# A graph convolution and a routed expert layer on one core: one-hots, row loads, ranks and last stores rearranged

### What is the reference?

```python
def reference(x, src, dst, edge_weight, ...):
    x = x + gnn(layernorm(x), W, bias, src, dst, edge_weight)
    x = x + ffn(layernorm(x)[None], ...)[0]
    return x

def gnn(x, W, bias, edge_row, edge_col, edge_val):       # 3125 nodes, 53125 edges, 256 -> 256
    h = x @ W
    msgs = h[edge_col] * edge_val[:, None]
    return segment_sum(msgs, edge_row, num_segments=3125) + bias

def ffn(x, ...):                 # 3125 tokens, 4 experts, 4 heads; 32768 edges and one loop a node
    h = (x_flat @ W_gat).reshape(M, HEADS, NUM_EXPERTS)
    e = leaky_relu(a_src[src] + a_dst[dst], negative_slope=0.2)
    ee = exp(e - segment_max(e, dst)[dst])
    alpha = ee / (segment_sum(ee, dst)[dst] + 1e-16)
    agg = segment_sum(h[src] * alpha[:, :, None], dst).reshape(M, 16) + b_gat
    scores = layernorm(agg, ln_gamma, ln_beta).reshape(M, HEADS, NUM_EXPERTS).mean(1)
    topk_s, topk_i = top_k(scores, 2)
    w = softmax(topk_s)
    for ei in range(4):
        g = where(topk_i == ei, w, 0.0).sum(-1)
        hh = gelu(x @ W1[ei] + b1[ei], approximate=False)     # 256 -> 512
        out = out + g[..., None] * (hh @ W2[ei] + b2[ei])     # 512 -> 256
    return out
```

### What does the change do?

- Of the 18 lane one-hots of a sort turn, ScalarE makes 12; VectorE makes the other six in one comparison, in pairs, from a 16-bit copy of the lanes, behind a wait for the counting two turns back.
- Six loads of expert rows, which followed the last gathered block, now wait, with those that follow them, for the stored sums and the transposed edge columns.
- ScalarE's order at the scores: the second part's exponential comes after one tile's diagonals instead of two, its root before the first combined tile is copied instead of after the second, its gate exponential after the third instead of the fourth. It waits for the second part's gates ahead of the last two copies.
- The ranks come from three wide comparisons, three additions and three subtractions, with four constants, instead of six times a comparison, an addition and a subtraction.
- TensorE runs 18 matmuls of 512 columns, whose results nobody reads, once the first part's variance is there.
- The stores of VectorE's 12 tiles go out from GpSimd's queue, TensorE's 13 stay with SyncE.

```diff
--- before.py
+++ after.py
@@ -113,10 +113,11 @@
     FIRST_AT = 40
     Y_EARLY, Y_GT, DIAGS = 1, 7, 4
     NODE_PARTS = (range(0, 13), range(13, NT))
-    PE_TILES = [t for t in NODE_PARTS[0]]
+    PE_TILES = [t for t in range(len(NODE_PARTS[0]) + 0)]
     DVE_TILES = [t for t in range(NT) if t not in PE_TILES]
     B2_ROWS = 68
     T5 = 5
+    LANES_DVE = 6
     TWICE = 64
     STATS_DVE = 9
     SPOTS_FIRST, SPOTS_STEP = 5, 6
@@ -251,6 +252,7 @@
         tmp1, n_ = part(region, n_, [C1], I32)
         lo2, n_ = part(region, n_ranked, [C2T])
         hi2, n_ = part(region, n_, [C2T])
+        lo2_h, n_ = part(region, n_, [C2T], F16)
         assert n_ <= n_tiled
         val2, n_ = part(region, n_, [C2T + LOOPS * U2])
         pos2, n_ = part(region, n_sorting, [C2T])
@@ -329,7 +331,9 @@
         S1, _ = part(big_m, n_, [U, P])
         cnt = [part(big_m, i * NT * NG, [NT, NG])[0] for i in range(6)]
         cnt_i, _ = part(big_m, 6 * NT * NG, [NT, NG], I32)
-        ol1, _ = part(big_m, 0, [2, CG, P], BF16)
+        ol1, n_ = part(big_m, 0, [2, CG - LANES_DVE, P], BF16)
+        ol1_pairs, _ = part(big_m, n_, [2, LANES_DVE * P], BF16)
+        ol1_pairs = ol1_pairs.rearrange("p s (h l e) -> p s h l e", l=P, e=2)
         by_g = [part(big_g, i * NT * NG, [NG, NT])[0] for i in range(3)]
         key2 = sb("key2", [P, C2], I32)
         src2 = sb("src2", [P, C2], I32)
@@ -416,7 +420,7 @@
             up_mm up_free down_mm down_taken y_ready
             cols_ready cols_T across_ready across_T carried exp_in exp_out to_node_ready carry_mm carry_copied
             sums_ready sums_sent var_c std_c wexp_in wexp_out
-            gate_ready diag_ready combined_mm out_by_act out_by_dve out_sent b2_ready""".split()
+            gate_ready diag_ready combined_mm out_by_act out_by_dve out_sent rows_sent b2_ready""".split()
         S = {n: sem(n) for n in names}
         h_sent = [sem(f"h_sent{u}") for u in range(T5)]
         gathered = [sem(f"gathered{u}") for u in range(U)]
@@ -503,24 +507,18 @@
                 sp.wait_ge(y_stored[s], 16 * (EX // 2) * (NBLK + 1))
             sp.wait_ge(S["down_mm"], 2 * TB + EX * (NBLK * TB + 1))
             sp.wait_ge(gat_in[len(ENDS) - 1], 16 * (ENDS[-1] - ENDS[-2]))
-            for t in range(Y_EARLY, Y_EARLY + 6):
-                load_y(t)
             sp.wait_ge(S["sums_sent"], 16 * len(ENDS))
             sp.wait_ge(S["cols_T"], 1)
-            for t in range(Y_EARLY + 6, Y_EARLY + 14 + Y_GT):
+            for t in range(Y_EARLY, Y_EARLY + 14 + Y_GT):
                 load_y(t)
             sp.wait_ge(S["carried"], 1)
             for t in range(Y_EARLY + 14 + Y_GT, NT):
                 load_y(t)
 
-            for t in range(NT):
-                if t in PE_TILES:
-                    sp.wait_ge(S["out_by_act"], PE_TILES.index(t) + 1)
-                else:
-                    sp.wait_ge(S["out_by_dve"], DVE_TILES.index(t) + 1)
-                rows = P if t < NT - 1 else N_LAST
-                sp.dma_start(out[t * P:t * P + rows, :], xs[0:rows, t, :]).then_inc(S["out_sent"], 16)
-            sp.wait_ge(S["out_sent"], 16 * NT)
+            for n, t in enumerate(PE_TILES):
+                sp.wait_ge(S["out_by_act"], n + 1)
+                sp.dma_start(out[t * P:(t + 1) * P, :], xs[:, t, :]).then_inc(S["out_sent"], 16)
+            sp.wait_ge(S["out_sent"], 16 * len(PE_TILES))
 
 
         @block.gpsimd
@@ -618,6 +616,11 @@
             for t in range(NT):
                 pool.indirect_dma_start(node_sums[:, t, :], None, sums_dram,
                                         bass.IndirectOffsetOnAxis(ap=endpos[:, t:t + 1], axis=0)).then_inc(sums_in[int(t in NODE_PARTS[1])], 16)
+            for n, t in enumerate(DVE_TILES):
+                pool.wait_ge(S["out_by_dve"], n + 1)
+                rows = P if t < NT - 1 else N_LAST
+                pool.dma_start(out[t * P:t * P + rows, :], xs[0:rows, t, :]).then_inc(S["rows_sent"], 16)
+            pool.wait_ge(S["rows_sent"], 16 * len(DVE_TILES))
 
 
         def ln_a_act(act):
@@ -738,7 +741,7 @@
 
             def squares(g, side):
 
-                for u in range(CG):
+                for u in range(CG - LANES_DVE):
                     last = nc.scalar.activation(ol1[:, side, u, :], iota16[:, 0:P], ACT.Square, scale=-1.0, bias=lo2[:, ds(g * CG + u, 1)])
                 last.then_inc(S["squares_ready"], 1)
 
@@ -908,15 +911,17 @@
                 act.wait_ge(y_stored[s], 16 * (EX // 2) * (NBLK + 1))
             act.wait_ge(S["gate_ready"], 1)
             gate_diagonals(0)
+            joined_exp(1)
             gate_diagonals(1)
-            joined_exp(1)
             for n in range(2, len(PE_TILES) + 1):
+                if n == len(NODE_PARTS[0]):
+                    act.wait_ge(S["gate_ready"], 2)
                 if n < len(PE_TILES):
                     gate_diagonals(n)
+                if n == 2:
+                    score_root(1)
                 combined_leaves(n - 2)
-                if n == 3:
-                    score_root(1)
-                if n == 5:
+                if n == 4:
                     gate_exp(1)
             combined_leaves(len(PE_TILES) - 1)
 
@@ -1064,7 +1069,9 @@
                 pe.wait_ge(S["ol_ready"], g + 1)
                 pe.wait_ge(S["cnt_copied"], g + 1)
                 for u in range(CG):
-                    last = nc.tensor.matmul(bank[0][:, u * NT:(u + 1) * NT], ol1[:, side, u, :],
+                    by_dve = u - (CG - LANES_DVE)
+                    lanes = ol1[:, side, u, :] if by_dve < 0 else ol1_pairs[:, side, by_dve // 2, :, by_dve % 2]
+                    last = nc.tensor.matmul(bank[0][:, u * NT:(u + 1) * NT], lanes,
                                             OH[:, ds(g * CG + u, 1), :].rearrange("p a t -> p (a t)"), start=True, stop=True)
                 last.then_inc(S["cnt_mm"], 1)
 
@@ -1222,6 +1229,11 @@
                                             start=True, stop=True)
                 last.then_inc(S["carry_mm"], 1)
 
+            pe.wait_ge(S["var_c"], 1)
+            for n in range(18):
+                last = nc.tensor.matmul(bank[7][:, 0:512], ident_h[:, :], iota16[:, :], start=True, stop=True)
+            last.then_inc(S["warm_mm"], 1)
+            pe.wait_ge(S["warm_mm"], 2)
             for n, t in enumerate(PE_TILES):
                 pe.wait_ge(y_loaded[t // 2], 16 * min(2, NT - t // 2 * 2))
                 pe.wait_ge(S["diag_ready"], n + 1)
@@ -1366,6 +1378,7 @@
             steps.mark(V.tensor_copy(lo2[:, 0:C2], key2[:, :]))
             steps.done(V.tensor_copy(hi2[:, 0:C2], key_tile))
             steps.done(V.tensor_scalar(keyc2[:, 0:C2], hi2[:, 0:C2], float(P), MIDDLE, ALU.mult, ALU.subtract))
+            steps.mark(V.tensor_copy(lo2_h, lo2))
             steps.done(V.tensor_tensor(keyc2[:, 0:C2], keyc2[:, 0:C2], lo2[:, 0:C2], ALU.add))
             dve.nop().then_inc(S["keys_ready"], 1)
             dve.wait_ge(S["geq_mm"], 1)
@@ -1407,6 +1420,11 @@
                     last = V.tensor_tensor(pay_oh[:, v, :].rearrange("p (h l e) -> p h l e", l=L, e=2), shaped(ochunk, L),
                                            spread(pay16[:, v, col], L), ALU.mult)
                 last.then_inc(S["hots_ready"], 1)
+                if g >= 2:
+                    dve.wait_ge(S["cnt_mm"], g)
+                V.tensor_tensor(ol1_pairs[:, side, :, :, :], iota2[:, :, :].unsqueeze(1).to_broadcast([P, LANES_DVE // 2, P, 2]),
+                                lo2_h[:, (g + 1) * CG - LANES_DVE:(g + 1) * CG].rearrange("p (h e) -> p h e", e=2).unsqueeze(2).to_broadcast([P, LANES_DVE // 2, P, 2]),
+                                ALU.is_equal)
                 V.tensor_tensor(OH[:, g * CG:(g + 1) * CG, :], iota16[:, 0:NT].unsqueeze(1).to_broadcast([P, CG, NT]),
                                 hi2[:, g * CG:(g + 1) * CG].unsqueeze(2).to_broadcast([P, CG, NT]), ALU.is_equal).then_inc(S["tile_hots_ready"], 1)
 
@@ -1747,14 +1765,17 @@
                 steps.done(V.tensor_tensor(row_of, row_of, row(1), ALU.add))
 
                 steps.done(V.tensor_reduce(score.rearrange("p e t -> p t e"), row_of.rearrange("p t (h e) -> p t e h", e=EX), AX, ALU.add))
-                steps.mark(V.memset(rank, 0.0))
+                for a in range(EX):
+                    steps.mark(V.memset(rank[:, a, :], float(EX - 1 - a)))
                 steps.done(V.tensor_scalar(score, score, 1.0 / HEADS, None, ALU.mult))
-                for a in range(EX):
-                    for b in range(a + 1, EX):
-                        steps.done(V.tensor_tensor(small[:, 0, :], score[:, a, :], score[:, b, :], ALU.is_ge))
-                        steps.mark(V.tensor_tensor(rank[:, b, :], rank[:, b, :], small[:, 0, :], ALU.add))
-                        steps.mark(V.scalar_tensor_tensor(rank[:, a, :], rank[:, a, :], 1.0, small[:, 0, :], ALU.add, ALU.subtract))
-                        steps.wait()
```

(8 more changed lines are left out.)

### What does the profiler show before the change?

The page is one execution under the profiler, slowest core; times in us unless marked ns, Lnnn a source line. Parts: engine busy times, 40 slices in busy tenths (PEclk is TensorE's granted clock), DMA queues, the critical chain, the costliest instruction groups (busy, mean ns, idle before and its releaser), DMA issues.

```text
span 1301.3 us, 21831 instructions
## 1 busy us (share of the span) xinstructions
PE 1054.1 (81%) x4641; PEld 703.4 (54%) x4641; DVE 782.9 (60%) x2600; ACT 801.3 (62%) x1935; POOL 768.7 (59%) x816
## 2 busy tenths in 40 slices
PE   3988989468888888677666776999999999999326
PEld 1465555246667666444333443756666675668325
DVE  6799987678877777787787775901020303104457
ACT  5499999726776666599988894733332424333134
POOL 3260000647777777777777775177777777778440
PEclk9898888758877787788999888999999999999568
DMA  4020000325655555333333335412111211212942
GB/s 141 33 75 1 0 0 0 124 58 177 201 174 177 177 181 171 105 105 105 105 105 105 105 104 77 142 27 75 42 42 42 58 42 41 57 42 52 357 159 91
DMA packets 73336, 126.15 MB, mean 97 GB/s; under 512 B 20700, under 2 KB 51234, under 8 KB 73298
## 3 DMA queue, kind: packets, MB, share of 16 engines
q0 software_dynamic: 31728, 64.95, 19.3%
q1 hardware_dynamic: 38428, 57.60, 12.9%
q10 hardware_dynamic: 3142, 3.20, 0.7%
HBM read 102.19 MB, written 23.49 MB: 97 GB/s over the span
## 4 chain that ended last, share of the span: by engine, by line
POOL 26%; PE 22%; DMA 19%; issue 14%; DVE 9%; ACT 8%; ACTq 1%; DVEq 1%; SPq 0%; POOLq 0%
POOL big_g L607 21%; DMA big_m<-h_rows,region 17%; PE bank L1104 9%; POOL big_m L593 3%; PE bank L1045 2%; PE bank L1137 2%; ACT big_m L742 2%; PE bank L1067 2%; PE bank L938 2%; ACT big_g L769 1%; DVE big_g L1497 1%; DVE xs L1446 1%; ACT big_m L754 1%; POOL big_m L619 1%; PE bank L1111 1%
## 5 line engine op out<-in xcount | busy, mean ns | idle before, releaser
L593 POOL DMA_INDIRECT big_m<-h_rows,region x440 | 421.3, 957 | 291.7 <-issue 204.0
L1104 PE MATMUL bank<-big_m 128*128 128x256 f32 x880 | 324.5, 489 | 132.4 <-DMA big_m<-h_rows,region 97.8
L607 POOL DMA_INDIRECT big_g<-gat_rows,src_sorted x281 | 280.3, 997 | 120.7 <-issue 85.3
L1104 PEld LDWEIGHTS bank<-big_m 128*128 128x128 f32 x880 | 181.2, 236 | 250.0 <-DVE xs L1446 107.3
L1446 DVE TENSOR_TENSOR xs<-xs,bank 128x256 f32 x440 | 182.8, 415 | 122.9 <-PE bank L1104 97.0
L1180 PE MATMUL bank<-big_w,big_h 128*128 128x256 f32 x800 | 186.8, 381 | 0.6 <-ACT big_y L841 0.6
L1171 PE MATMUL bank<-big_t,big_w 128*128 (+1 forms) x448 | 175.8, 548 | 1.3 <-DVEq L1609 0.8
L1180 PEld LDWEIGHTS bank<-big_w,big_h 128*128 128x128 f32 x800 | 146.5, 191 | 35.0 <-issue 9.6
L1171 PEld LDWEIGHTS bank<-big_t,big_w 128*128 128x128 f32 x448 | 79.3, 191 | 87.2 <-issue 82.7
L832 ACT ACTIVATE big_h<-bank,b_sb 128x512 f32<-128x512 f32 (+1 forms) x112 | 69.8, 632 | 89.5 <-PE bank L1171 88.3
L841 ACT ACTIVATE big_y<-bank 128x256 f32<-128x256 f32 x100 | 38.1, 383 | 138.0 <-PE bank L1182 138.0
(11 more groups left out here) (383 smaller groups left out, 1532.6 us busy)
## 6 DMA issues: line engine op xcount, KB each, us to landing
big_t<-gat_key_rows SPq DMA_DIRECT2D x24, 768.0 KB, 4.5
expert_rows<-big_y SPq DMA_DIRECT2D x24, 512.0 KB, 2.9
big_m<-h_rows,region POOLq DMA_INDIRECT x440, 2.8
big_g<-gat_rows,src_sorted POOLq DMA_INDIRECT x281, 2.4
big_w<-in_L_ffn_W SPq DMA_DIRECT2D x8, 512.0 KB, 7.4
big_g<-expert_rows SPq DMA_DIRECT2D x7, 512.0 KB, 14.2
h_rows<-big_y SPq DMA_DIRECT2D x25, 128.0 KB, 1.7
xs<-in_x ACTq DMA_DIRECT2D x1, 3072.0 KB
```

The costliest lines, as they stand in the source:

```text
L593: pool.indirect_dma_start(rows[:, k % slots, :], None, table, bass.IndirectOffsetOnAxis(ap=numbers[:, k:k + 1], axis=0)).then_inc(landed[k ...
L607: pool.indirect_dma_start(GT[:, k, :], None, gat_dram, bass.IndirectOffsetOnAxis(ap=src_sorted[:, k:k + 1], axis=0)).then_inc(gat_in[sum(k ...
L1104: nc.tensor.matmul(agg_bank(u), S1[:, u, :], msgs[:, u, :], start=True, stop=True).then_inc(S["slots_free"], 1)
```

### How long did it take before?

| | |
|---|---|
| median of 3 runs | 1308.36 us (1306.1 to 1308.88) |
| the profiled execution | 1303.06 us, its span 1301.3 us |
| busy PE / DVE / ACT / POOL | 1054.1 / 782.9 / 801.3 / 768.7 us |
| granted TensorE clock, mean | 0.879 of full speed |
| ScalarE's squares of the sort, line 742 | 288 in all, 85.8 us busy |
| expert rows loaded back in the tail | 24 loads of 512 KB |
| stores of rows at the end, line 522 | 25 |

### What happened to the run time?

The edit saved 1.5% of the run time.

The changed kernel takes 1289.02 us (median of 4 runs, 1288.21 to 1290.36) against 1308.62 us: a ratio of 0.9854, with a 95% interval of 0.9837 to 0.9871. That is 19.6 us less (17 to 21 us), where 13.9 us had been forecast; it lies at the low edge of the range.

What follows compares the result with a forecast made beforehand. It took VectorE to set the sort's turn and its chain to set the tail. Sort 1.5, held loads 4, ranks 2.6, waits 3.1 and queues 2.7 make 13.9 us: 1308.4 becomes 1294.5 us, between 1289 and 1301 us.

Steps and rivals of the forecast that it cites:

- The sort: Counting sort, 16 turns: moving six squares from ScalarE makes VectorE set the turn, saving 1.5 us in all.
- the tail: After the gathers: said to give most, through held loads 4 us, ranks 2.6, waits 3.1 and two queues 2.7.
- The new turn: Counting sort: VectorE, not ScalarE, sets the turn, near 9.0 us.
- The price of the comparison: VectorE in the sort: one added comparison of 768 elements costs about 0.5 us a turn.
- Holding the six loads of expert rows: Last store of sums, 7.54 us beside these loads: with them held the queue empties sooner, saving 4 us.
- a way to the other side: Slower case, 1312 us, chance 0.02: comparison adds 8 us, held loads delay node gathers, TensorE stalls and ends last.
- The ranks: Two score passes: 18 small operations shrink to about nine, saving 1.3 us in each pass, 2.6 us.
- The two waits for ScalarE in the second pass: VectorE waits 2.10 us for the exponential, 2.18 us for the root; new order gives back 1.2 and 1.9 us.
- Two queues for the last rows: Stores at the end: with two queues the last row leaves at once after VectorE's combination, saving about 2.7 us.
- The warm-up matmuls: TensorE ahead of the combination: its warm-up lies beside VectorE's chain; no saving was counted.

### Why the time fell, and where the prediction was right and wrong

The kernel became 19.6 us faster (1308.6 to 1289.0 us). The largest cause is the sort: six of 18 one-hots moved from ScalarE to VectorE, and the sort's result is there 9.4 us sooner (225.3 instead of 234.7 us). With this part alone the kernel took 1297.3 us against 1306.0 us, 8.7 us less. The rest comes from the tail: expert rows loaded later, shorter ranks, and two waits for ScalarE that nearly vanish. The forecast of 13.9 us had the direction right, and the size of the largest part wrong. That its sum came near is partly luck: in the two traces the sort gave 7.9 us more than was counted, and the tail 6.8 us instead of 12.4 us.

- **The sort was put at 1.5 us, and gave 9.4 us.** The prediction said that VectorE would take over as the engine that holds the turn, and it did: before, TensorE waited 11.8 us for ScalarE and VectorE 10.3 us for TensorE; after, ScalarE waits 30.0 us. It mis-sized both turns. The pace before was read from two turns (17.8 us, so 8.9 us a turn), where twelve turns average 9.11 us. The new turn was put at 9.0 us by adding the new comparison to listed durations and idle time. In the traces listed durations overlap: from start to start VectorE's turn without a wait was 8.20 us (202.94 to 211.14 us), the comparison adds 0.46 us, and the turn measured 8.66 us. The small difference of two nearly equal numbers, times 13 turns, was the whole term: by counting matmuls 13 turns are 7.9 us shorter (102.28 to 221.36 us before, 100.08 to 211.30 us after). The 2.2 us by which these begin sooner come on top; 0.7 us go at the sort's end. Of the 2.2 us, 0.8 us were there before the sort began, where nothing was changed (ScalarE's first square starts at 85.03 instead of 85.83 us), and the rest comes from the two turns of one-hots with which ScalarE opens the sort, which the prediction left out.
- **That VectorE holds the sort was shown by moving fewer.** With two one-hots on VectorE instead of six, its turn fell to 8.39 us, the gathers began at 222.7 us, 3.1 us sooner than with six, and the kernel took 1292.3 us against 1305.3 us.
- The price of the comparison was right, about 0.5 us. The Trainium skill, VectorE: DVE Perf Modes, in its section on the TRN2 errata, gives for such an operation 58 cycles and the elements divided by the mode's factor, at 0.96 GHz. For 768 elements at a factor of 2 that is an estimate of 0.46 us, and of 0.19 us for two one-hots (256 elements); the turns here grew by 0.46 and 0.19 us over 8.20 us, so this case agrees.
- **Holding the six loads of expert rows was put at 4 us.** The two profiles show 3.0 us. Alone the held loads gave 5.6 us (1300.4 against 1306.0 us), and the time from the issue of the last store of sums to the first gather behind it fell from 7.8 to 2.5 us. The mechanism was right: the loads filled the DMA engines (a share of 1.03 and 417 GB/s from 1214 to 1222 us, the store being issued at 1214.7 us) while the chain waited for that small store. That the later loads would be free, because the combination needs them late, was the step's miss: they now run beside the gathers of the second part's sums, the last of which landed 5.1 us after its issue instead of 2.2 us. The prediction had named this only as a way to the other side.
- **The ranks were put at 1.3 us in each pass, and gave 1.2 us in the first.** From its start to its last gate operation it is 13.2 us instead of 14.5 us.
- **The two waits for ScalarE in the second pass were put at 1.2 and 1.9 us.** They fell from 2.10 to 0.42 us and from 2.18 to 0.34 us, 3.5 us together. But 1.5 us were lost at once: the second pass waits 1.68 us for its gathered sums, where it had waited 0.15 us. Two edits meet here. With the new order and ranks but the early loads it waits 0.15 us; with the held loads but the old order it waits 0.38 us; with both it waits 1.4 to 1.7 us in all three traces. The prediction added the parts up as if each stood alone. Their times point the same way: the sort, the held loads, and the order with ranks and warm-up gave 8.7, 5.6 and 6.5 us alone, 20.8 us in sum, and 15.9 us together in one kernel with one queue.
- **Two queues for the last rows were put at 2.7 us, and this step failed.** Relative to VectorE's last addition the end came 0.7 us later (7.8 us behind it instead of 7.1 us), and the two times that the forecast subtracted, 1297.2 and 1294.3 us, differ by 2.9 us and not 2.7 us. The prediction took VectorE's additions for the end of the chain, as the chain of the profile has it. In truth the single queue stood at tile 12 until TensorE's last tile was copied, and then issued twelve stores at 0.5 us each: the span ended 10.3 us after that copy before the change, 10.3 us with one queue put back, and 10.3 us with only the scores' order, ranks and warm-up matmuls changed. In this last kernel VectorE's part became 5.4 us shorter, TensorE's only 3.3 us. So the second queue is worth 1.4 us in the traces against one queue in order of number, by keeping VectorE's gain from being lost behind TensorE. It also costs 3.3 us: with all stores on SyncE in the order of readiness the span ended 4.5 us after the last addition, and the kernel took 1284.9 us (ratio 0.9842, which the times alone do not tell from 0.9854 with two queues). The prediction took it that the last row leaves at once; it did (landed at 1283.2 us), but GpSimd then spent 5.06 us in a DRAIN at the program's end, and the span ended only at 1288.6 us.
- The warm-up matmuls were said to lie beside the chain. They do with two queues; TensorE's path they did shorten. Before, TensorE had been idle for 23.7 us, and the granted clock was 0.50 (1.2 GHz) from 1258 to 1262 us; after, behind the 18 extra matmuls, it is 1.00 (2.4 GHz) from 1248 to 1256 us, and the first eight matmuls of the combination run in 1.97 us, where eight took 3.43 us. What they are worth alone was not tried.
- The terms as the traces have them, -9.4, -0.1, -3.0, -4.4 and +0.7 us, make -16.2 us. In the two profiled executions the untouched gathers took 3.5 us longer after (973.0 against 969.5 us), which leaves 12.7 us. The timed runs show 19.6 us. The profiled execution before lay 5.6 us below its timed runs and that after 1.3 us above, and from the store of sums to the gather behind it the trace of the changed kernel took 1.8 to 2.2 us more than the others with held loads. What moves the gathers' stretch from 967.8 to 973.2 us between traces was not found, and 3.4 us of the 19.6 us stay unaccounted for.

### What carries over to other kernels?

Where three engines share a loop nearly evenly, read the pace of each from start to start over a dozen turns, and move only as much work as makes them level: two one-hots did more than six. The chain that ended last can name an engine whose slack a queue hides; when a queue sends results in a fixed order, look for the entry at which it stands, and put the entries in the order in which they get ready before adding a second queue. A small store on the chain should not share the DMA engines with bulk loads that have time; but ask which small transfer the loads meet next. Look also at what ends the program: here the last transfer cost most when GpSimd issued it, and next most when it was the tile of 53 rows on SyncE's queue.

### What did the runs show of the hardware?

- With the last rows sent from GpSimd's queue the span ended 5.5 us after the last of them had landed (1283.16 us, end at 1288.63 us), and GpSimd's DRAIN at the program's end filled 5.06 us of this. In all eight traces this DRAIN ended 4.1 to 6.6 us after GpSimd's last DMA was issued; in the others that was beside the tail's other work. What it waits for no trace shows. The landing itself hardly differs: a median of 2.2 us from issue on GpSimd's queue, 1.7 us on SyncE's, in the same kernel. The Trainium skill, DMA: Bandwidth & Descriptors, section Specifications, gives about 1 us against 0.6 us to the first byte for these two paths; the difference in landing agrees with that. The 5 us at the end are the DRAIN and not the first byte.
- The last tile, with 53 rows, sent from SyncE's queue kept only about one of the 16 DMA engines busy (a share of 0.04 to 0.07 from 1280 to 1283 us), and SyncE waited 3.8 us from the end of its issue; sent from GpSimd's queue it landed 1.9 us after its issue. Full tiles on SyncE's queue landed in 1.7 us.
- A store of 216 KB took 2.5 to 4.7 us from its issue to the gather behind it when no bulk loads were under way, and 7.2 to 8.7 us beside loads of 512 KB on another queue. The last gather of 128 rows of sums landed in 2.2 to 2.3 us with these loads done, and in 5.1 to 5.4 us beside them.
- The untouched stretch of gathers by GpSimd varied by 5.4 us over the eight traces (967.8 to 973.2 us). Most of it lies in the gathers of the attention's rows (399.9 to 405.0 us), less in those of `h_rows` (567.0 to 569.1 us).
